# A GNN kernel's work list: three 16-bit entries a half, or one packed 32-bit word

## The edit

A half's list entry becomes two 16-bit numbers that are read as one 32-bit word: bits 0 to 15 hold the group count, bits 16 to 23 the first tile, bits 24 to 28 a batch bound. The word of an even half holds the batch at which its pair begins, the odd word just before it the batch at which that pair ends, and the setup's selection matrix is widened for that. A step reads three words on DVE and PE and two on ACT, where it read seven (nine on PE in GIN and RGCN) and four 16-bit entries. Each field is then taken out with a mask, or with a shift and a mask, and kept in a register (`snap`).

```diff
@@ -21,7 +21,8 @@
 HALF = 512
 PAIR = 2 * HALF
 ROWS = HALF // P
-LW = 3
+LW = 2
+WORD = 1 << 16
 NPAIR = -(-N // PAIR)
 NHALF = 2 * NPAIR
 BLOCKS = PAIR // P
@@ -227,6 +228,7 @@
         ident = sb("ident", [P, P])
         ones = sb("ones", [P, P])
         lists2 = sb("lists2", [1, (NHALF + 1) * LW], U16)
+        words = lists2[:, :].bitcast(I32)
 
 
         dst_i = flat(res_in[:, 0:2, :])[:, 0:TILES].bitcast(I32)
@@ -239,7 +241,7 @@
         list2_rows = sb("list2_rows", [NHALF + 1, LW], U16)
         whole = sb("whole", [NHALF, 1], I32)
         tile_no, odd_f = flat(v[:, 2:4, :])[:, 0:TILES], flat(v[:, 4:6, :])[:, 0:2 * NPAIR + 2]
-        chosen, mirror = t_rep[0:NHALF, 0:NHALF], bt[:, :]
+        chosen, mirror = t_rep[0:NHALF, 0:NHALF + 1], bt[:, :]
         RUN = 2 * P
         tiles_dst = flat(v[0:HT, 0:2, :])
         same, run = hid[0:HT, 0, 0, 0:RUN], hid[0:HT, 0, 0, RUN:2 * RUN]
@@ -358,18 +360,21 @@
 
             return not isinstance(it, int) or 0 <= it < NPAIR
 
-        def unsigned(entries, kind):
+        def packed(entries, kind):
 
             return nc.values_load_multi_w_load_instructions(
-                entries, engines=[kind], min_val=0, max_val=(1 << 16) - 1,
-                skip_runtime_bounds_check_because="unsigned entries that the setup computes and clamps")[1]
-
-        def batch_range(e0, e1):
-            return e0.with_bounds(min_val=0, max_val=BATCHES), e1.with_bounds(min_val=0, max_val=BATCHES)
-
-        def items_of(t0, i0, i1):
-
-            return t0.with_bounds(min_val=0, max_val=TILES - EVERY), i0, i1
+                entries, engines=[kind], min_val=0, max_val=(1 << 31) - 1,
+                skip_runtime_bounds_check_because="entries that the setup computes and clamps")[1]
+
+        def group_of(eng, word):
+            return eng.snap((word & (WORD - 1)).with_bounds(min_val=0, max_val=WORD - 1))
+
+        def tile_in(eng, word):
+
+            return eng.snap(((word >> 16) & 255).with_bounds(min_val=0, max_val=TILES - EVERY))
+
+        def batch_in_word(eng, word):
+            return eng.snap(((word >> 24) & 31).with_bounds(min_val=0, max_val=BATCHES))
 
         def tile_of(t0, i0, i, j):
             return (t0 + (i - i0) * GROUP + (EVERY + j)).with_bounds(min_val=0, max_val=TILES - 1)
@@ -440,28 +445,35 @@
 
         def pair_list(eng, kind, row):
 
-            i0, t0, e0, i1, t1, e1, i2 = unsigned(lists2[0:1, bass.ds(row * LW, 2 * LW + 1)], kind)
-            return batch_range(e0, e1), (items_of(t0, i0, i1), items_of(t1, i1, i2))
+            first, second, third = packed(words[0:1, bass.ds(row, 3)], kind)
+            i1 = group_of(eng, second)
+            return ((tile_in(eng, first), group_of(eng, first), i1),
+                    (tile_in(eng, second), i1, group_of(eng, third))), (first, second, third)
+
+        def even_list(eng, kind, row):
+
+            items, (first, second, third) = pair_list(eng, kind, row)
+            return (batch_in_word(eng, first), batch_in_word(eng, third)), items
+
+        def odd_list(eng, kind, row):
+
+            items, (first, second, third) = pair_list(eng, kind, row)
+            return (batch_in_word(eng, second), batch_in_word(eng, first)), items
 
         def single_list(eng, kind, row):
 
-            i0, t0, e0, i1 = unsigned(lists2[0:1, bass.ds(row * LW, LW + 1)], kind)
-            return items_of(t0, i0, i1)
-
-        def wide_list(eng, kind, row):
-
-            i0, t0, e0, i1, t1, same_e, i2, t2, e1 = unsigned(lists2[0:1, bass.ds(row * LW, 3 * LW)], kind)
-            return batch_range(e0, e1), (items_of(t0, i0, i1), items_of(t1, i1, i2))
+            first, second = packed(words[0:1, bass.ds(row, 2)], kind)
+            return tile_in(eng, first), group_of(eng, first), group_of(eng, second)
 
         def batch_list(eng, kind, it):
 
-            e0, i0, t0, e1 = unsigned(lists2[0:1, bass.ds((it * 2 + 2) * LW + 2, LW + 1)], kind)
-            return batch_range(e0, e1)
+            end, begin = packed(words[0:1, bass.ds(it * 2 + 1, 2)], kind)
+            return batch_in_word(eng, begin), batch_in_word(eng, end)
 
         def early_batches(eng, kind, body):
 
-            (end,) = unsigned(lists2[0:1, LW + 2:LW + 3], kind)
-            end = end.with_bounds(min_val=1, max_val=BATCHES)
+            (word,) = packed(words[0:1, 2:3], kind)
+            end = eng.snap(((word >> 24) & 31).with_bounds(min_val=1, max_val=BATCHES))
             with eng.Fori(0, end) as e:
                 body(e.with_bounds(min_val=0, max_val=BATCHES - 1))
             return end
@@ -617,7 +629,7 @@
         def _(pool):
             nc.gpsimd.iota(col_i[:, :], pattern=[[1, ROWS], [ROWS, P]], base=0, channel_multiplier=0).then_inc(iotas, 1)
             nc.gpsimd.iota(lane_i[:, :], pattern=[[1, 2 * P]], base=0, channel_multiplier=0).then_inc(iotas, 1)
-            nc.gpsimd.iota(odd_i[:, :], pattern=[[2, NPAIR + 1], [0, 2]], base=-1, channel_multiplier=0).then_inc(iotas, 1)
+            nc.gpsimd.iota(odd_i[:, :], pattern=[[2, NPAIR + 1], [4, 2]], base=-1, channel_multiplier=0).then_inc(iotas, 1)
             nc.gpsimd.iota(row_i[:, :], pattern=[[0, 1]], base=0, channel_multiplier=1).then_inc(iotas, 1)
             nc.gpsimd.iota(base_i[:, :], pattern=[[-PAIR, NPAIR], [HALF, 2]], base=TOP,
                            channel_multiplier=0).then_inc(iotas, 1)
@@ -952,7 +964,7 @@
                              start=True, stop=True).then_inc(pe_prep, 1)
 
             pe.wait_ge(prep_to_pe, 3)
-            nc.tensor.matmul(p_dense[0:NHALF, 0, 0:1], chosen, n_batches[0:NHALF, 0:1],
+            nc.tensor.matmul(p_dense[0:NHALF + 1, 0, 0:1], chosen, n_batches[0:NHALF, 0:1],
                              start=True, stop=True).then_inc(pe_prep, 1)
             pe.wait_ge(prep_to_pe, 4)
             for q in range(2):
@@ -1151,7 +1163,10 @@
 
                 def step(it):
                     if exists(it + 1):
-                        these, (now, after) = (wide_list if rel or k == 3 else pair_list)(pe, PT, it * 2 + 1)
+                        if rel or k == 3:
+                            these, (now, after) = odd_list(pe, PT, it * 2 + 1)
+                        else:
+                            now, after = pair_list(pe, PT, it * 2 + 1)[0]
                     elif exists(it):
                         now = single_list(pe, PT, it * 2 + 1)
                     if k == 3:
@@ -1253,7 +1268,7 @@
             V.tensor_scalar(ident[:, :], colf[:, :], rowf[:, 0:1], None, ALU.is_equal)
             V.tensor_scalar(before[:, :], colf[:, :], rowf[:, 0:1], None, ALU.is_gt)
             V.tensor_scalar(mirror, colf[:, :], rowf[:, 0:1], float(P - 1), ALU.add, ALU.is_equal)
-            V.tensor_scalar(chosen, odd_f[0:NHALF, 1:NHALF + 1], rowf[0:NHALF, 0:1], None, ALU.is_equal)
+            V.tensor_scalar(chosen, odd_f[0:NHALF, 0:NHALF + 1], rowf[0:NHALF, 0:1], None, ALU.is_equal)
             V.drain()
 
             dve.wait_ge(edges_in, 16 * edge_loads)
@@ -1335,8 +1350,8 @@
 
             dve.wait_ge(pe_prep, 3)
             V.tensor_copy(list2_f[:, 0:1], p_edge[0:NHALF + 1, 0:1])
-            V.tensor_copy(list2_f[g, 1:2], first)
-            link(V.tensor_copy(list2_f[g, 2:3], p_dense[g, 0, 0:1]))
+            link(V.tensor_scalar(list2_f[:, 1:2], p_dense[0:NHALF + 1, 0, 0:1], 256.0, None, ALU.mult))
+            link(V.tensor_tensor(list2_f[g, 1:2], list2_f[g, 1:2], first, ALU.add))
             V.tensor_copy(list2_rows[:, :], list2_f[:, :]).then_inc(rows_ready, 1)
 
 
@@ -1560,7 +1575,7 @@
 
                 def gcn_step(it):
                     if exists(it + 1):
-                        these, (now, after) = pair_list(dve, PT, it * 2 + 2)
+                        these, (now, after) = even_list(dve, PT, it * 2 + 2)
                         each_batch(dve, *these, batch)
                         onehots(it + 1, 0, now)
                     scaled_sums(it, 1)
@@ -1626,7 +1641,7 @@
                 if k == 3:
                     embedded_sum(0)
                 early_batches(dve, PT, batch)
-                now, after = pair_list(dve, PT, 0)[1]
+                now, after = pair_list(dve, PT, 0)[0]
                 onehots(0, 0, now)
                 onehots(0, 1, after)
                 if k >= 4:
```

## The computation

```python
def _sage_conv(x, src, dst, Wl, bl, Wr, n_nodes):
    msg = x[src]
    summed = jax.ops.segment_sum(msg, dst, num_segments=n_nodes)
    cnt = jax.ops.segment_sum(jnp.ones((src.shape[0],), x.dtype), dst, num_segments=n_nodes)
    mean = summed / jnp.maximum(cnt, 1.0)[:, None]
    return mean @ Wl + bl + x @ Wr
...
x = _layernorm(x + _L0_gnn_ref(...), axis=-1)   # SAGE x3
x = _layernorm(x + _L1_gnn_ref(...), axis=-1)   # GIN with edge embeddings
x = _layernorm(x + _L2_gnn_ref(...), axis=-1)   # GCN x2
x = _layernorm(x + _L3_gnn_ref(...), axis=-1)   # relational x2, 8 types
```

## Where the time went without the edit

| | before |
|---|---|
| time, median of 3 runs | 6359.36 us (6351.02 to 6365.32) |
| the profiled execution's time / its span | 6364.1 us / 6361.8 us |
| PE busy | 4679.3 us (74%) |
| PE weight loads busy | 3044.6 us (48%) |
| DVE busy | 3375.3 us (53%) |
| ACT busy | 2414.5 us (38%) |
| GpSimd (POOL) busy | 1893.1 us (30%) |
| granted TensorE clock, mean | 0.888 of full speed |

### Its profile

The page is one execution under the profiler, slowest core; times in us unless marked ns, Lnnn a source line. Parts: engine busy times, 40 slices in busy tenths (PEclk is TensorE's granted clock), DMA queues, the critical chain, the costliest instruction groups (busy, mean ns, idle before and its releaser), DMA issues. The chain is left out here.

```text
span 6361.8 us, 119674 instructions
## 1 busy us (share of the span) xinstructions
PE 4679.3 (74%) x25114; PEld 3044.6 (48%) x25115; DVE 3375.3 (53%) x10494; ACT 2414.5 (38%) x4967; POOL 1893.1 (30%) x1886
## 2 busy tenths in 40 slices
PE   6887778566768888766675666675888886777776
PEld 3554444333435555444442333343766664666663
DVE  4443433555545555466665666674444443555556
ACT  2432332344337777445553444442222221222223
POOL 5531660644033331054403323202322202222210
PEclk9999889777879999987888888897999999889889
DMA  4553654444334444344432434332333323322323
GB/s 126 184 170 115 201 195 153 137 149 149 111 96 143 143 145 136 106 131 140 133 119 94 131 124 132 119 130 82 100 107 104 108 91 100 94 92 92 94 85 104
DMA packets 429795, 789.79 MB, mean 124 GB/s; under 512 B 69303, under 2 KB 75250, under 8 KB 429716
## 3 DMA queue, kind: packets, MB, share of 16 engines
q1 hardware_dynamic: 375060, 671.58, 31.6%
q0 software_dynamic: 54656, 117.32, 7.2%
HBM read 480.10 MB, written 308.53 MB: 124 GB/s over the span
## 5 line engine op out<-in xcount | busy, mean ns | idle before, releaser
L1036 PE MATMUL p_agg<-onehot,msg 128*128 128x512 f16 (+1 forms) x2848 | 1226.2, 431 | 940.6 <-DVE onehot L1441 702.1
L630 POOL DMA_INDIRECT raw<-node_s,src_i x980 | 939.6, 959 | 1999.8 <-DVE msg L1432 797.0
L1441 DVE TENSOR_SCALAR onehot<-iota,dst_f,negbase 128x512 f16<-128x512 f16 (+1 forms) x2848 | 1098.4, 444 | 677.3 <-issue 191.9
L1038 PE MATMUL p_agg<-onehot,msg 128*128 128x512 f16 (+1 forms) x2848 | 1233.9, 433 | 0.0
L1036 PEld LDWEIGHTS p_agg<-onehot,msg 128*128 x2848 | 295.2, 104 | 1342.9 <-issue 1218.5
L1432 DVE TENSOR_TENSOR msg<-raw,msg x140 | 171.6, 1226 | 691.4 <-ACT msg L751 685.0
L1492 DVE BATCH_NORM_STATS2 stats<-v_ring 128x6 f32 (+1 forms) x1960 | 426.7, 280 | 183.3 <-ACT v_ring L829 129.3
L630 POOL DMA_INDIRECT raw<-node_x,src_i x392 | 376.8, 961 | 426.8 <-issue 415.1
L821 ACT ACTIVATE o<-v_ring,nmr,rstd 128x128 f32 (+1 forms) x1176 | 472.3, 483 | 75.9 <-DVE nmr L1508 70.3
L1038 PEld LDWEIGHTS p_agg<-onehot,msg 128*128 x2848 | 296.0, 104 | 261.6 <-issue 104.4
L1419 DVE SCALAR_TENSOR_TENSOR hid<-type_in,p_wide 128x512 f32<-128x512 f32 x448 | 248.7, 615 | 312.6 <-PE p_wide L1016 238.4
(11 more groups left out here) (258 smaller groups left out, 7885.2 us busy)
## 6 DMA issues: line engine op xcount, KB each, us to landing
node_s<-o SPq DMA_DIRECT2D x392, 256.0 KB, 2.2
feature<-u SPq DMA_DIRECT2D x294, 256.0 KB
h_in<-feature SPq DMA_DIRECT2D x294, 256.0 KB, 2.8
node_x<-o SPq DMA_DIRECT2D x294, 256.0 KB, 2.0
res_in<-node_x SPq DMA_DIRECT2D x294, 256.0 KB, 2.8
h_in<-node_x SPq DMA_DIRECT2D x196, 256.0 KB, 2.7
h_in<-node_s SPq DMA_DIRECT2D x196, 256.0 KB, 4.0
h_t<-dinv_scratch SPq DMA_DIRECT2D x196, 256.0 KB, 3.9
```

The source lines that it names most:

```text
L630: nc.gpsimd.indirect_dma_start(out=raw[:, (e % RING) * BATCH + j, :], out_offset=None, in_=src_d, in_offset=bass.IndirectOffsetOnAxis(ap=s ...
L1036: nc.tensor.matmul(p_agg[:, a, :], tile_ap(msg, t, 0, D), oh, start=first, stop=True, skip_group_check=True)
L1038: return nc.tensor.matmul(p_agg[:, a, :], tile_ap(msg, t, D, 2 * D), oh, start=False, stop=True, skip_group_check=True)
L1441: return V.tensor_scalar(tile_ap(onehot, slot), iota[:, :], dst_f[:, bass.ds(t, 1)], negbase[:, bass.ds(it * 2 + a, 1)], ALU.subtract, ALU ...
```

## Measured

Faster: a run takes 2.3% less time than it did.

The changed kernel takes 6215.16 us (median of 8 runs, 6209.05 to 6219.79), against 6359.84 us for the kernel before in 8 runs. The ratio is 0.9769, with a 95% interval of 0.9759 to 0.978: it is faster by about 145 us.

The account below looks back on a forecast made before the run. The prediction took register work at step heads to bound the kernel wherever DVE or PE leads. Some three quarters of 384 steps at 0.5 us made 145 us less: 6215 us, with 6130 to 6300 us as the range.

Parts of the forecast that it names:

- the two terms of the sum: On DVE per step: 0.88 us less for the shorter list read, against 0.38 us for the added field operations.
- The read's time goes with its registers: List read at each step's head: about 220 ns per further entry, so DVE's falls from 1618 to about 740 ns.
- The read lies on the path: At step heads, register work on DVE or PE sets the time where that engine leads; some three quarters of 384 steps.
- ACT gains nothing: Steps held by ACT, like those held by the gathers or DMA, were put at no gain.
- The fields' price: Seven added fields on DVE: three masks at 40 ns, four shift-and-mask at 65 ns, together 0.38 us; 0.6 with moves.
- The net: Gain per step after the fields: DVE 0.3 to 0.5 us, PE about 0.65, or about 1.0 in GIN and RGCN.
- The way to the other side: Eleven separate operations and seven moves cost DVE about 1 us against 0.88 saved; DVE leads most steps; 6395 us; slower 0.04.

## Afterwards

### Why the time came out as forecast, and the two terms of the sum did not

The kernel went from 6359.84 to 6215.16 us, and 6215 us was forecast. The cause is that each step's list read takes three registers instead of seven (nine on PE in GIN and the relational rounds; two instead of four on ACT), and that this is worth more than the operations that unpack the fields cost. Both halves were measured apart. With the unpacking put on the old list and all reads left long the kernel took 6577.91 us: the unpacking costs 215 us. From there to the changed kernel is 363 us, for 1046 us less of reads, 0.35 us for each. (ACT alone also has 366 register operations fewer in the changed kernel, some 23 us of its sequencer; they are in the 363.) With the packed list and all reads made long again it took 6529.9 us, 315 us over the changed kernel for 910 us more of reads: again 0.35 us for each. That the total came out within 1 us of the forecast is luck, as the two sizes behind it were both wrong.

- **The read's time goes with its registers: right.** From 302 ns for one entry and 1618 ns for seven it was put at 220 ns a register, so about 740 ns for three; 755 ns was measured on DVE, and 492 ns for two on ACT against 896 ns for four. The width of an entry (16 or 32 bits) shows nothing: 214 ns for each further 32-bit word ((755 - 327) / 2). The Trainium skill, Runtime: NRT & Kernel Launch, in its section on instruction fetch mechanics, puts the runtime's own loads of registers from HBM at about 200 ns a register even in bulk; these reads from SBUF agree, with 214 to 220 ns. The floor of about 600 ns for a `tensor_load` that the Trainium skill has in DMA: Bandwidth & Descriptors, in the section on latency and other measured facts, does not hold for these reads from SBUF, where one register took 302 ns.
- **The read lies on the path: right, and the gain was put too low.** It was taken as 0.88 us in three quarters of 384 steps, 253 us; the reads gave 363 us. The step that failed is the one that let a step gain on one engine, the one that leads, and put DVE's figure there. Making the reads long again on DVE, PE and ACT alone cost 94, 163 and 64 us, together 321, and all at once 315: the engines' heads add up over the kernel, as different rounds hang on different ones. PE's long reads cost 71 us in GIN and 84 us in the first relational round, DVE's 36 us in the third SAGE round, 21 in the first GCN and 35 in the second relational round. PE's share is the largest, and its read had shrunk most, by 443 us in sum against 388 on DVE.
- **ACT gains nothing: wrong.** Steps held by ACT were put at no gain. ACT's reads are worth 64 us, nearly all in the first two SAGE rounds (59 of the 61 us by which the profiles differ). Why there is not shown: ACT has no normalisations in these rounds, but the first relational round has none either and lost nothing.
- **The fields' price: wrong, and also too low.** It was taken as 0.38 us a step on DVE, 109 us in three quarters of the steps, with a shift and its mask as one fused operation of 65 ns. They are two operations, so a step has eleven on DVE (4280 in all), and each takes some 74 ns from start to start, not the 40 to 45 ns of its busy time: 0.81 us a step, against the 1.0 us a step that DVE's reads gave in the mean (387.8 / 384). Yet with DVE's operations alone on the old list the kernel lost 85 us, less than the 109. What the sum lacked is the cost on the other two engines: the operations of PE and ACT are the other 130 of the 215 us.
- **The net:** both terms were short by about the same, 110 us of gain and 106 us of cost, so the difference came out as forecast: 253 - 109 = 144 us then, 363 - 215 = 148 us now (145 by the medians of the two kernels; the kernel before took 3 us more beside the runs with the operations). Nothing in the working made the two errors equal. In sequencer time the change nets only some 0.2 us a step on DVE and 0.3 us on each of PE and ACT (an estimate from the sums of the reads and the distance of the operations' starts), where 0.5 us on the leading engine was taken; but all three engines gain. The hit on the total confirms the reading of the loads, not the sum.
- **The way to the other side** was that eleven operations and seven moves would cost DVE 1 us a step, more than the read saves, and the kernel would take 6395 us. The eleven operations came, the moves did not (as many as before), and with 0.81 us a step they left DVE's sequencer 0.2 us of gain. On the clock they also cost less per us than the read at the step's head: 0.27 us (85 / 317) against 0.37 us (94 / 254). That this is because they stand in several places of a step is likely, but not shown. The fields take back 59% of what the reads give (215 / 363).
- **What the waits showed.** PE's idle time before its accumulations that no other engine ended fell from 195.5 to 136.7 us, and that before the relational products from 81.2 to 43.1 us. First the kernel before, then after (engine, what waited, who ended it: us in total, times, longest):

```profile
PE p_agg L1036 <- DVE onehot L1441: 702.1, 257, 46.2
PE p_agg L1036 <- issue: 195.5, 183, 10.3
...
PE p_wide L1016 <- issue: 81.2, 53, 2.0
```

```profile
PE p_agg L1048 <- DVE onehot L1456: 748.3, 305, 46.4
...
PE p_agg L1048 <- issue: 136.7, 181, 11.5
...
PE p_wide L1028 <- issue: 43.1, 48, 1.1
```

  The wait for DVE's one-hots before the accumulations grew by 46 us at the same time: a shorter read on PE lets it arrive earlier at work that DVE has not made yet. With PE's reads alone long again this wait fell to 647.7 us and PE's own idle time there rose to 277.8 us. That is where part of PE's saved 443 us went.
- **The second GCN round** lost 7 us, 947.4 to 954.7. Its steps go from 20.5 to 20.6 us in pairs and from 15.4 to 15.5; they stayed so with all reads long again (954.3 us). This round does not hang on the reads. With the operations alone on the old list it took 951.3 us. Why the changed kernel is another 3 us slower is not shown.
- **The clock carries a part.** Stretches at 1.2 GHz sum to 1431 us before, 1321 us after, and 1727 us with the operations added to the old list, while the number of matmuls is the same and PE's busy time is 4679.3, 4646.5 and 4795.5 us. So the operations raised PE's busy time by 116 us while the kernel lost 215 us, and with ACT's reads alone long again the first SAGE round lost 41 us, with PE busy 33 us longer at a granted clock of 0.93 instead of 0.99. It seems that a delay at a step's head can be paid twice, as idle time and as slower matmuls, but no run changed the clock alone. How much of the 116 us lies on the path was not run apart.

### What to carry to other kernels

Price a register load by its registers, and put each engine's load to its own step's head: here 0.2 us a register, eight rounds of 48 steps and three engines made 363 us. Pack what a step needs into few words, but count every mask and shift as an operation of its own, on each engine that does it, and by the distance between starts (74, 92 to 97 and 63 ns here) and not by its busy time, since fields take back over half; fields that need no shift would cost less (not run). And test a gain and its price apart: a total that comes out as forecast can hide two wrong terms, as it did here.

### What the runs showed of the hardware that was not expected

Seven-word reads on DVE alternate between two lengths from step to step, as the address advances by 8 bytes. In the second GCN round, with DVE's reads alone made seven words long, three steps in a row:

```profile
L365 DVEq TENSOR_LOAD <-lists x1: 1031/1031/1031, 3601.2 to 3601.2; - x1
```

```profile
L365 DVEq TENSOR_LOAD <-lists x1: 1629/1629/1629, 3621.8 to 3621.8; - x1
```

```profile
L365 DVEq TENSOR_LOAD <-lists x1: 1036/1036/1036, 3637.3 to 3637.3; - x1
```

The kernel before, with seven 16-bit entries, has 1604 to 1616 ns in eight reads of the same round, and PE, whose rows are odd, stays at 1.7 us with seven words. An effect of the address would fit (DVE's starts advance by 8 bytes, so that two positions within 16 bytes take turns), but was not tested.

A us of the small register operations seems to cost more of the total than a us of reads, 0.60 (215 / 355) against 0.35 (363 / 1046). That is their busy time. Counted by the distance of their starts (74 ns on DVE, 95 on PE, 63 on ACT) the same operations fill about 730 us, an estimate from the medians of the trace, and the figure is 0.29.
